# Two-layer cross-attention: waits for the context stage's stores moved from the end of that stage into the programs of the next one

## What was changed

The semaphores of the stores (`k_out`, `v_out`, `g_out`, `w1_out`) are made in `program` and handed to both blocks in a `ContextStores`. The waits at the end of SyncE's context program are gone; the same waits stand at the head of SyncE's attention program, and once more in GpSimd's, ahead of the zeroing of the padding of `e`. No other engine waits for the stores.

```diff
+@dataclass
+class ContextStores:
+    k_out: list
+    v_out: list
+    g_out: object
+    w1_out: list
+    k_units: int = 0
+    v_units: int = 0
...
+        stores.k_units, stores.v_units = len(kunits), len(vunits)
...
                         sp.dma_start(split_weights[i], (wq_hl, wo_hl)[i][:].bitcast(F32)).then_inc(w1_out[i], 16)
-
-            for r in range(K_RING):
-                sp.wait_ge(k_out[r], 16 * len(range(r, len(kunits), K_RING)))
-            for e in range(2):
-                for r in range(2):
-                    sp.wait_ge(v_out[e][r], 16 * len(range(2 * r + e, len(vunits), 4)))
-            sp.wait_ge(g_out, 16)
-            for i in range(2):
-                sp.wait_ge(w1_out[i], 16)
...
         block = ctx.enter_context(nc.Block())
 
+        def wait_context_stores(queue):
+            for r in range(K_RING):
+                queue.wait_ge(stores.k_out[r], 16 * len(range(r, stores.k_units, K_RING)))
+            for e in range(2):
+                for r in range(2):
+                    queue.wait_ge(stores.v_out[e][r], 16 * len(range(2 * r + e, stores.v_units, 4)))
+            queue.wait_ge(stores.g_out, 16)
+            for i in range(2):
+                queue.wait_ge(stores.w1_out[i], 16)
+
         @block.sync
         def _(sp):
 
+            wait_context_stores(sp)
             for g in range(G):
                 sp.wait_ge(keys_zeroed, g + 1)
                 load_keys(sp, 0, g, 0)
...
+            wait_context_stores(pool)
             nc.gpsimd.memset(e[:, :, NT * GL:E_ROW], 0.0).then_inc(consts, 1)
```

More of the change, by code:

```diff
@@ L19 @@
 from contextlib import ExitStack
+from dataclasses import dataclass
 import concourse.bass as bass
@@ L55 @@
 PASSES = ((0, 0), (0, 1), (1, 0))
+K_RING = 3
+@dataclass
[6 more added lines that the diff above has]
+    v_units: int = 0
 def program(nc, xT, ctxT, mask, L0_WqT, L0_WkT, L0_WvT, L0_WoT, L0_bo, L1_Wq, L1_Wk, L1_Wv, L1_Wkip, L1_Wvip,
@@ L68, in program @@
         sb = lambda name, shape, dt: ctx.enter_context(nc.sbuf_tensor(name, shape, dt))
+        stores = ContextStores(
+            k_out=[ctx.enter_context(nc.semaphore(f"k_out{i}")) for i in range(K_RING)],
+            v_out=[[ctx.enter_context(nc.semaphore(f"v_out{e}{i}")) for i in range(2)] for e in range(2)],
+            g_out=ctx.enter_context(nc.semaphore("g_out")),
+            w1_out=[ctx.enter_context(nc.semaphore(f"w1_out{i}")) for i in range(2)])
         wq_hl = sb("wq_hl", [P, 2, KC, C], F32R)
@@ L76, in program, with context_block @@
                       {"wq0": L0_WqT, "wo0": L0_WoT, "wq1": L1_Wq, "wo1": L1_Wo}, xT[0], keys, values, values_ip, gram,
-                      split_weights, wq_hl, wo_hl, x_hl, craw)
+                      split_weights, wq_hl, wo_hl, x_hl, craw, stores)
         attention_block(nc, [xT, x1T, outT], split_weights, [L0_bo, L1_bo], keys, values, mask, values_ip, gram,
-                        wq_hl, wo_hl, x_hl)
-def context_block(nc, ctxT, weights, later_weights, x0, keys, values, values_ip, gram, split_weights, wq_hl, wo_hl, x_hl, craw):
+                        wq_hl, wo_hl, x_hl, stores)
+def context_block(nc, ctxT, weights, later_weights, x0, keys, values, values_ip, gram, split_weights, wq_hl, wo_hl, x_hl, craw, stores):
     K0, V0, KIP, VIP, K1, V1 = range(6)
@@ L93, in context_block @@
     BANKS = 6
-    K_RING = 3
     k_chunks = lambda j: [(j, 0, KM * P), (j, KM * P, C - KM * P)]
@@ L156, in context_block @@
         k_hi, k_lo = sem("k_hi"), sem("k_lo")
-        k_out = [sem(f"k_out{i}") for i in range(K_RING)]
+        k_out, v_out, g_out, w1_out = stores.k_out, stores.v_out, stores.g_out, stores.w1_out
         v_cp = [sem(f"v_cp{e}") for e in range(2)]
-        v_out = [[sem(f"v_out{e}{i}") for i in range(2)] for e in range(2)]
         kip_cp = [sem(f"kip_cp{e}") for e in range(2)]
@@ L163, in context_block @@
         norm_ps, norm_mx, norm_r = sem("norm_ps"), sem("norm_mx"), sem("norm_r")
-        g_ps, g_cp, g_sc, g_out = sem("g_ps"), sem("g_cp"), sem("g_sc"), sem("g_out")
-        w1_out = [sem(f"w1_out{i}") for i in range(2)]
+        g_ps, g_cp, g_sc = sem("g_ps"), sem("g_cp"), sem("g_sc")
         def units_of(chunk):
@@ L577, in _, with attention_block @@
                         ip_partials(ip, mps[ip == vipb]).then_inc(ip_ps, 1)
-def attention_block(nc, xs, split_weights, bias, keys, values, mask, values_ip, gram, wq_hl, wo_hl, x_hl):
+def attention_block(nc, xs, split_weights, bias, keys, values, mask, values_ip, gram, wq_hl, wo_hl, x_hl, stores):
     PV_LAG = (6, 8)
```

## The program it belongs to

```python
q = split_heads(x @ Wq.T)                 # 20 heads of 32
k = split_heads(ctx @ Wk.T); v = split_heads(ctx @ Wv.T)
out = merge_heads(softmax(q @ k.T * D ** -0.5) @ v)
x = out @ Wo.T + bo + x
```

## The kernel as it stood

| What | Value |
|---|---|
| time, median of 3 runs | 1281.21 us (1279.53 to 1282.85) |
| profiled execution | 1280.84 us, span 1279.1 us |
| TensorE busy | 1238.4 us, 97% of the span |
| VectorE / ScalarE / GpSimd busy | 58% / 49% / 35% |
| TensorE idle just before its first attention matmul (167.91 us) | 3.2 us |
| granted TensorE clock, 152.0 to 167.9 us | 1.00 |
| granted TensorE clock, 167.9 to 170 us | 0.86 |
| granted TensorE clock, 170 to 173 us | 0.53 |
| granted TensorE clock, 173 to 300 us | 1.00 |

### One profiled run, no edit

The page is one execution under the profiler, slowest core; times in us unless marked ns, Lnnn a source line. Parts: engine busy times, 40 slices in busy tenths (PEclk is TensorE's granted clock), DMA queues, the critical chain, the costliest instruction groups (busy, mean ns, idle before and its releaser), DMA issues.

```text
span 1279.1 us, 23614 instructions
## 1 busy us (share of the span) xinstructions
PE 1238.4 (97%) x7742; PEld 1032.3 (81%) x7742; DVE 744.4 (58%) x1363; ACT 630.7 (49%) x2013; POOL 445.8 (35%) x391
## 2 busy tenths in 40 slices
PE   8999988999999999999999999999999999999986
PEld 8999976787777777777788888888888888888864
DVE  4334457666666666665446666666666666666653
ACT  4323425444444444444655655555665555656530
POOL 1200014333241423323244443544435444454331
PEclk9999999999999999999999999999999999999997
DMA  6788622232231313235233231312213122130111
GB/s 235 251 299 301 236 50 50 71 91 87 58 104 46 114 44 99 70 116 154 71 120 92 56 90 42 89 27 74 73 43 89 31 77 67 49 98 22 58 61 43
DMA packets 105354, 123.08 MB, mean 96 GB/s; under 512 B 43579, under 2 KB 69163, under 8 KB 104975
## 3 DMA queue, kind: packets, MB, share of 16 engines
q1 hardware_dynamic: 101551, 104.80, 27.4%
q0 software_dynamic: 3680, 16.78, 3.8%
HBM read 82.95 MB, written 37.26 MB: 94 GB/s over the span
## 4 chain that ended last, share of the span: by engine, by line
PE 77%; DVE 3%; ACT 3%; issue 2%; POOL 1%; SPq 0%; DMA 0%; DVEq 0%; ACTq 0%; POOLq 0%
PE a_proj_ps L1260 40%; PE a_t_ps L1202 10%; PE a_s_ps L1179 10%; PE a_o_ps L1237 6%; PE a_t_ps L1218 5%; PE a_g_ps L1218 4%; ACT a_e L993 2%; PE a_s_ps L1260 1%; ACT a_pT L966 1%; DVE a_o_hl L1019 1%; DVE a_prod L1065 1%; DVE a_row_max L1031 0%; PE a_t_ps L1260 0%; DMA a_pT<-a_pipT 0%; DVE a_q_hl L1137 0%
## 5 line engine op out<-in xcount | busy, mean ns | idle before, releaser
L815 POOL TENSOR_TENSOR a_e<-a_e,a_den 128x616 f32<-128x616 f32 (+1 forms) x160 | 191.3, 1195 | 588.3 <-DVE a_den L1053 588.3
L1260 PE MATMUL a_proj_ps<-x_hl,wq_hl 128*128 128x512 f32 x1200 | 306.4, 400 | 3.2 <-PEq L123 3.2
L1260 PE MATMUL a_proj_ps<-a_o_hl,wo_hl 128*128 128x512 f32 x1155 | 297.6, 402 | 5.6 <-DVE a_o_hl L1019 5.6
L1260 PEld LDWEIGHTS a_proj_ps<-x_hl,wq_hl 128*128 128x128 f32 x1200 | 217.9, 189 | 61.5 <-issue 16.9
L1260 PEld LDWEIGHTS a_proj_ps<-a_o_hl,wo_hl 128*128 128x128 f32 x1155 | 210.7, 190 | 61.4 <-issue 12.6
L966 ACT ACTIVATE a_pT<-a_t_ps 96x1024 f32<-96x1024 f32 x160 | 163.5, 1022 | 154.6 <-PE a_t_ps L1202 90.2
L993 ACT ACTIVATE a_e<-a_s_ps,a_row_max 128x73 f32<-128x73 f32 x640 | 194.2, 337 | 0.0
L1179 PE MATMUL a_s_ps<-a_key_bd,a_q_hl 128*128 128x308 f32 x960 | 174.6, 317 | 5.0 <-issue 2.7
L1202 PEld LDWEIGHTS a_t_ps<-a_ident,a_e 128*96 128x96 f32 x1280 | 141.7, 126 | 41.0 <-issue 30.2
L1202 PE MATMUL a_t_ps<-a_ident,a_e 128*96 128x128 f32 x1280 | 167.4, 274 | 2.1 <-ACT a_pT L966 2.1
L1179 PEld LDWEIGHTS a_s_ps<-a_key_bd,a_q_hl 128*128 128x128 f32 x960 | 139.0, 189 | 12.9 <-issue 7.5
(11 more groups left out here) (103 smaller groups left out, 1333.1 us busy)
## 6 DMA issues: line engine op xcount, KB each, us to landing
a_res<-xT SPq DMA_DIRECT2D x40, 256.0 KB, 3.0
x1T<-a_outs SPq DMA_DIRECT2D x40, 256.0 KB, 3.1
a_xraw<-x1T SPq DMA_DIRECT2D x40, 256.0 KB, 2.8
a_xraw<-xT SPq DMA_DIRECT2D x35, 256.0 KB, 2.8
a_res<-x1T SPq DMA_DIRECT2D x35, 256.0 KB, 3.2
outT<-a_outs SPq DMA_DIRECT2D x35, 256.0 KB, 3.1
keys<-kst SPq DMA_DIRECT2D x20, 308.0 KB, 3.5
a_key_bd<-keys SPq DMA_DIRECT2D x320, 19.2 KB, 2.2
```

The source lines that it names most:

```text
L815: nc.gpsimd.tensor_tensor(v, v, r.unsqueeze(3).to_broadcast([P, 2, HG, keys_of(layer)]), ALU.mult).then_inc(prob_done, 1)
L1260: mm = nc.tensor.matmul(bank, w[:, a, k, c * P:(c + 1) * P], rhs[:, b, k, :], start=(k == 0 and a == b == 0), stop=(k == k_of - 1 and a == 1))
```

## On the chip

New time over old: 0.9977, so close to no change.

| | before | after |
|---|---|---|
| median | 1280.3 us (1277.57 to 1283.85, 20 runs) | 1277.4 us (1275.51 to 1280.24, 20 runs) |
| ratio of the times, 95% interval | | 0.9977 (0.9969 to 0.9985) |
| span of the profiled execution | 1279.1 us | 1275.1 us |
| mean granted TensorE clock of that execution | 0.991 | 0.994 |

The account below looks back on a forecast made before the run. Bound: all engines held for the last context store's landing. An earlier start gives 2.0 us if the clock still sinks, 3.2 us if not, about even odds; likeliest 1278.7 us, range 1276.9 to 1280.5 us.

Parts of the forecast that it names:

- The landing of the last store sets the start of the next stage: End of context stage: every engine is held for the last store's landing, so TensorE's first query projection starts only at 167.91 us.
- the 2.0 us of the sum: First query projection: TensorE leaves at 165.9 us, once the last store is issued, instead of 167.9, gaining 2.0 us.
- landing near 167.1 us: Last context store: issue ends at 165.59 us, landing 1.8 us after issue, so near 167.1 us.
- The keys cap the gain at 3.2 us: First scores: first head group's keys land by about 171.4 us, against scores at 174.57, allowing up to 3.2 us.
- The clock: 2.0 us if it still sinks, 3.2 us if not, at even odds: First 15 projection matmuls: shorter idling may keep the clock up, worth 1.8 us, some 1.2 passing the keys; about even odds.
- The shift reaches the end: Behind the passage: nothing is bound by another start than this, so the whole shift reaches the kernel's end.
- The other side: TensorE stalls on the keys and the clock then stays low: Scores: stalling on keys keeps the clock low through one or two projections, 1.8 us each; could give 1282.9 us; slower 0.03.

Follow-up runs that it names:

- the first experiments: Early follow-ups, among them: changed kernel, TensorE alone waiting for the stores again, ratio 1.0005; kernel before, 16 more matmuls in TensorE's idle time, 0.9985.

## Looking back

### Why the prediction was right, and where its clock step failed

The time came down by 2.9 us, from a median of 1280.3 to 1277.4 us, ratio 0.9977 (0.9969 to 0.9985); the forecast was 2.5 us. The main cause is that TensorE no longer stands idle while the last store of the context stage lands: 1.42 us instead of 3.22 us. In the traces this acts twice: TensorE starts its first projection 1.8 us earlier, and it keeps its clock at this place (in four of four profiled executions with at most 1.42 us of idling, against two of four with 3.0 to 3.2 us). Two runs show the cause. When TensorE alone was made to wait for the stores again, with all other engines as early as with the change, no gain was left (ratio to the kernel before 1.0005, 0.9992 to 1.0017). When, in the kernel before, TensorE's idle time was filled with matmuls that nobody needs, with every wait left where it was, a good part of the gain came (0.9985, 0.9976 to 0.9995).

- **The landing of the last store sets the start of the next stage.** Right. The idle time ahead of the first projection fell from 3.22 to 1.42 us; the 2.0 us of the sum measured 1.8, because TensorE started 0.53 us behind the end of the last store's issue (166.74 and 167.27 us after the change), where the forecast put 0.3. Every engine used to wait for this landing, 1.90 us in the chain of waits after the change; now SyncE and GpSimd alone do. The forecast's landing near 167.1 us does not follow from its own terms (165.59 + 1.8 is 167.4), yet it is the right time: the 1.90 us count from the start of the issue, 0.52 us behind the start of the eviction, and 164.73 + 0.52 + 1.90 is 167.15. The Trainium skill, "DMA: Bandwidth & Descriptors", section "Anatomy of one DMA — SWDGE (gpsimd) path", gives a DMA that GpSimd issues a fixed cost of about 2.0 us, most of it the receipt of the last write, and adds the moving of the data to that. The trace's 1.8 to 1.9 us for these stores, which SyncE issues, are a little less, with the moving of their 130 to 160 KB in them.
- **The keys cap the gain at 3.2 us.** Right in kind, 0.3 us off in size. The first scores came 2.86 us earlier and waited 1.24 us for keys, whose loads start only once the last values have landed. With the keys waiting for the stores of the keys alone, the scores came another 0.49 us earlier (6.49 us after VectorE's last eviction instead of 6.98) and waited for VectorE instead.
- **The clock: 2.0 us if it still sinks, 3.2 us if not, at even odds.** This step failed in its base, though its sum of 2.5 us came near the measured 2.9. It took for granted that the clock always sinks in the kernel before, as the one trace showed it (0.53 of full speed, its lower level of 1.2 GHz for most of 170 to 173 us; 15 matmuls in 5.26 us). A second profiled execution of the same kernel idled for 3.24 us, kept its clock at 1.00 and ran them in 3.70 us. So the gain has two sizes: against an execution that loses its clock, the scores come 2.86 us earlier; against one that keeps it, 1.39 us (8.37 us after the eviction instead of 6.98). The term was also a little too large: the forecast took 5.26 - 3.45 = 1.8 us, with the 3.45 us from a later group of 15; with the clock up the 15 at this place took 3.70 us, which makes it 1.56. With these sizes the sum closes: 1.80 us of earlier start and 1.56 us of clock, less 0.50 us of longer waiting at the scores (1.24 us for the keys instead of 0.74 with the keys early), are 2.86 us.
- **The nearness of 2.5 to 2.9 us is partly luck.** The 2.9 us are the difference of two distributions, and their interval reaches from 1.9 to 4.0 us, so the times do not tell how the two sizes mix. The mean granted clock was 0.9926 in 23 runs of the kernel before, 0.9923 in the 12 runs in which TensorE alone waited, 0.9936 in the 12 runs with TensorE's idle time filled and 0.9934 in 20 runs after the change. An estimate from these: 0.0008 of 1280 us is 1.0 us from the clock, with the 1.39 us of the earlier start 2.4 us. The forecast of 1278.7 us also began 0.9 us too high, at the 1281.21 us of three runs, where 20 runs gave 1280.3.
- **The shift reaches the end.** Right as far as it can be followed: at the value product, 40 us behind the last eviction, 2.89 us are still there. Behind that, other sinkings of the clock blur it: the two profiled executions differ by 2.2 us from causes outside this passage and the end of the context block.
- **The other side: TensorE stalls on the keys and the clock then stays low.** Half of it happened. The stall came, 1.24 us long, but the clock stayed at 1.00 through it.

Left open: why one execution loses its clock after such an idle time and the next does not. In one of the two that lost it, the clock fell 1.5 us after TensorE had begun again, in the other 0.2 us before it began. The Trainium skill, "TensorE: Matmul & The Clock Gate", section "What's actually happening", says that the clock follows how busy TensorE has been and that the gate's count runs free of the kernel's start. That would let one idle time end differently from run to run; no trace here shows the count itself.

Also open is the kernel in which TensorE waits for the stores behind ten idle-filling matmuls. It took 0.9966 (0.9953 to 0.9978, 6 runs) where 0.999 was expected; its passage was as expected (scores 8.07 us after the eviction), and the rest (1.7 us in its profiled execution) came from stretches that the experiment does not touch. Its interval overlaps that of the change, although TensorE starts as late as before. So the times show that the idle time counts, but not how much the earlier start adds to the clock; that share rests on the traces (scores at 6.98 us against 8.37, with the clock up in both).

### What to carry to other kernels

A wait for stores belongs to the engine that reads the data or reuses the buffer, not ahead of a point where all engines meet: there each engine pays for the landing (1.8 us here), and TensorE may pay a second time with its clock (15 matmuls in 5.2 instead of 3.7 us). Split the wait by what the next load reads, too: that moved the first scores another 0.49 us here. And before a single trace's clock is put into a sum, take a second execution, or the spread of the times: two executions of one kernel differed here by as much as the change was worth (1280.84 and 1278.07 us).

### What the runs showed of the hardware that was not expected

- The granted clock after an idle time is a matter of the single execution, and the length of the idle time does not sort the outcomes. After 3.0 to 3.2 us of idling it sank in two of four profiled executions. At the value product near 666 us it sank behind 1.53 us in one execution of the kernel before, and stayed at 1.00 behind 1.77 us in another and behind 1.24 us after the change. So it is not shown that the 1.42 us that are left are safe, only that four executions kept their clock there.
- One such sinking costs about 1.5 us (15 matmuls in 5.17 or 5.26 us instead of 3.69 or 3.70), and the spread of the times goes with it. Of the 23 runs of the kernel before beside the first experiments, the four with a mean granted clock of 0.991 took 1282.1 us on average, the two with 0.995 took 1277.9 us.
